# Cross-attention on one core: a new order of the correction, normalisation and addition steps beside the score and value matmuls

## The chip, the cores and the metric

One core of a Trainium2 chip. The metric is the device time of one execution in microseconds (us), the median of three runs; lower is better. TensorE (PE) multiplies, ScalarE (ACT) does exponentials and copies out of PSUM, VectorE (DVE) does maxima, reciprocals and additions, GpSimd (POOL) does additions and splits between SBUF buffers, SyncE (SP) issues the DMAs. The engines run their own queues in order and wait for each other by semaphores.

## The reference

Two batches of 512 queries and 1024 keys, width 256, 16 heads of 64, all float32:

```
qh, kh, vh = q @ W_qs, k @ W_ks, v @ W_vs            (16 heads of 64)
attn = softmax(qh . kh / 8)
out  = (attn . vh) @ fc_w + fc_b
x    = out + residual
result = (x - mean(x)) * rsqrt(var(x) + 1e-5) * ln_g + ln_b
```

## The kernel before

Heads are worked in pairs; a **phase** n (0 to 15, about 25 us each) is one pair of one batch, eight pairs per batch. `PENULT` is phase 14 and `LAST` is 15. To keep float32 precision with faster matmuls, operands are split into a high and a low part (`q_hi` and `q_lo`, and so on) and three products are added.

In a phase the keys come in eight chunks of 128, numbered c = 8n to 8n+7. For each chunk PE computes the scores into one of two PSUM buffers `st` (`scores`, line 636), on top of the row maxima that ACT (`seed_scores`, 868) or, for the first four chunks of phases 14 and 15, PE itself (`begin_scores`, 619, from `negrow`) has put there. ACT takes the exponential into one of four `probs` buffers (`exps`, 858). PE multiplies by the values into `heads` (`times_v`, 651). The chunks' exponentials are also summed elementwise into `ksum` by seven additions a phase, "add kt" for kt = 1 to 7 (`add_chunk`): on POOL in phases 0 to 13 (line 424), on DVE in phases 14 and 15 (line 1074). `exps` of chunk c waits until the addition of chunk c-4 has read its buffer. After the seventh addition PE sums over the partitions (`denominators`, 660).

While phase n runs, its neighbours are finished and prepared. Pair n-1: ACT keeps the heads (`keep_heads`, 831) and the denominators (`keep_denominators`, 837), DVE makes the reciprocals (`reciprocals`, 1046 to 1053: transpose, reciprocal, transpose). Pair n-2: POOL multiplies (`normalise`, 430, writing `o_norm`), ACT rounds to the high part (`heads_hi`, 841), POOL makes the low part (`heads_lo`, 435, writing `o_lo`), PE projects (`project_out`, 689, three products a tile, waits for `o_lo`) and DVE adds to `y` (`add_y`, 1086). Pair n+2 and n+3: PE projects new keys (562) and queries; ACT writes `k_hi` (818), DVE writes `k_lo` (972), and the first `times_v` of the phase waits for that `k_lo`, since both use the PSUM bank `heads`. PE also takes maxima sweeps for phase n+1 (597), which DVE reduces (990, 997); `join_max`, `turn_max` and `widen_max` put them together, and for phases 14 and 15 `mask_max` (1035) writes `negrow`.

The result of batch 0 is complete after phase 9. Its row statistics (DVE, 1093 and 1097) and `deviation` (POOL, 440 and 442: two small instructions per row tile) are done in phases 10 and 11, two of the four tiles in each, and POOL scales the tiles in phase 14 (`scale_first`, 447, 450 and 452).

The end: the last three pairs' projections go into PSUM accumulators that `set_base` (ACT, 852) has filled with `y`. Pairs 13 and 14 are added by `add_pair` (PE, 671: three products a tile), which waits for `o_lo` of its pair, pair 15 by `add_last_heads` (PE, 678) from `o_norm` that DVE writes tile by tile (`normalise_last`, 1063; it waits until `o_lo` of pair 14 is there, since `o_norm` is overwritten). Then DVE does the layer norm of four tiles, and each is stored.

The order of every engine's queue is written out by hand in the loops over n, and the listing shows them.

Of the kernel before, what the change touches and what calls it, by code (L numbers as in the profile page):

```python
# [6 lines left out]
ALU = mybir.AluOpType  # L7
# [38 lines left out]
def asks(n):  # L46

    return n + 3 if n + 3 < PHASES else None
# [106 lines left out]
def build(nc, x, ctx_in, W_qs, W_ks, W_vs, fc_w, fc_b, ln_g, ln_b, out):  # L155
    stack = ExitStack()
    with stack:
# [218 lines left out]
        def _(eng):  # L376
# [8 lines left out]
            def split_wqk(n):  # L385
                eng.wait_ge(wqk_in, 32 * (n + 1))
                hi, lo = wqk[n % 2]
                eng.tensor_copy(hi[:, :, :, :], wqk_raw[:, :, :, :]).then_inc(wqk_hi, 1)
                eng.wait_ge(wqk_hi, n + 1)
                eng.tensor_tensor(lo[:, :, :, :], wqk_raw[:, :, :, :], hi[:, :, :, :].bitcast(F32),  # L390
                                  ALU.subtract).then_inc(wqk_split, 1)
# [74 lines left out]
            for n in range(PHASES):  # L466
                if 2 <= n < LAST:
                    normalise(n - 2)
                if n == PENULT:
                    heads_lo(n - 2)  # L470
                    split_wo(n - 1)
                    scale_first(0)
                    scale_first(1)
                    normalise(n - 1)
                    scale_first(2)
                    scale_first(3)
                if n % 2 == 0 and n // 2 + 1 < GROUPS:
                    eng.wait_ge(aux_done, USE["v", n // 2, QT - 1] + 1)
                    split_wv(n // 2 + 1)
                if n < PENULT:  # L480
                    add_chunk(n, 1)
                if n + 3 < PHASES:
                    eng.wait_ge(aux_done, projected(("k", n + 1, 1)))
                    split_wqk(n + 3)
                if n < PENULT:
                    add_chunk(n, 2)
                    add_chunk(n, 3)
                if n >= 2 and n != PENULT:
                    heads_lo(n - 2)
                if n and n != PENULT:  # L490
                    split_wo(n - 1)
                if n == 2:
                    start_y(1)
                if n < PENULT:
                    for kt in range(4, KT):
                        add_chunk(n, kt)
                if n in (PAIRS + 2, PAIRS + 3):
                    deviation(2 * (n - PAIRS - 2))
                    deviation(2 * (n - PAIRS - 2) + 1)
            normalise(LAST - 1)  # L500
            heads_lo(LAST - 1)
            for t in range(QT, B * QT):
                deviation(t)
# [2 lines left out]
        def _(eng):  # L506
# [279 lines left out]
            times_v(KT * PHASES - 2)  # L786
            denominators(LAST)
            times_v(KT * PHASES - 1)
            for n in (LAST - 2, LAST - 1):
                add_pair(n, 0)  # L790
                add_pair(n, 1)
            add_last_heads(0)
            add_last_heads(1)
            for t in range(2, QT):
                add_pair(LAST - 2, t)
                add_pair(LAST - 1, t)
                add_last_heads(t)

        @block.scalar
        def _(eng):  # L800
# [84 lines left out]
            for n in range(PHASES):  # L885
# [14 lines left out]
                if n == 0:  # L900
                    k_hi(2, 0)
                seed_scores(c + 3)
                if n == 0:
                    k_hi(2, 1)
                elif prepares(n):
                    k_hi(n + 2, 0)
                    k_hi(n + 2, 1)
# [1 line left out]
                exps(c + 3)  # L909
                seed_scores(c + 4)  # L910
                seed_scores(c + 5)
                if 2 <= n < PENULT:
                    heads_hi(n - 2)
                if n:
                    keep_denominators(n - 1)
                exps(c + 4)
# [30 lines left out]
        def _(eng):  # L947
# [118 lines left out]
            def add_chunk(n, kt):  # L1066
# [4 lines left out]
                if kt > 1:  # L1071
# [2 lines left out]
                nc.vector.tensor_tensor(ksum[n % 2][:, :, :], left[:, :, :], probs[c % 4][:, :, :],  # L1074
                                        ALU.add).then_inc(ksum_last, 1)

            def add_y(n, half):
                key = ("out", n, half)
                b = n // PAIRS
                eng.wait_ge(aux_done, USE[key] + 1)  # L1080
                if n % PAIRS == 0:
                    eng.wait_ge(y_init, b + 1)
                else:
                    eng.wait_ge(y_done, 2 * (n - 1) + half + 1)
                tiles = y[:, b * QT + 2 * half:b * QT + 2 * half + 2, :]
                nc.vector.tensor_tensor(tiles, bank(key)[:, :].rearrange("p (t d) -> p t d", d=D), tiles,  # L1086
                                        ALU.add).then_inc(y_done, 1)
# [39 lines left out]
            for n in range(PHASES):  # L1127
# [36 lines left out]
                        widen_max(n + 1)  # L1164
                if n == PENULT:
                    adds(2, 2)
                if n in (PAIRS + 2, PAIRS + 3):
                    for t in (2 * (n - PAIRS - 2), 2 * (n - PAIRS - 2) + 1):
                        row_statistics(t)
                        row_moments(t)  # L1170
                swept(("left", 2), ("right", 2))
                if n == 0:
                    join_max(1)
# [7 lines left out]
                if n == 1:  # L1181
                    turn_lo(1, 0)
                    turn_lo(1, 1)
                if n and not asks(n):
                    reciprocals(n - 1)
                adds(4, 2)
                if n >= 2 and n < LAST:
                    add_y(n - 2, 0)
                    add_y(n - 2, 1)
                if n == PENULT:  # L1190
                    mask_max(LAST)
                swept(("left", 3), ("right", 3))
                adds(6, 2)
                swept(("extra", 3))
                if n and asks(n):
                    reciprocals(n - 1)
# [32 lines left out]
```

## Time and profile before

| | us |
|---|---|
| median of 3 runs | 434.65 (434.59 to 435.05) |
| the profiled execution: its time | 435.07 |
| the profiled execution: its span | 433.3 |
| PE busy | 417.8 (96%) |
| POOL busy | 362.5 (84%) |
| ACT busy | 312.0 (72%) |
| DVE busy | 279.1 (64%) |
| granted PE clock, mean | 0.996 of full |

The span is the stretch from the first to the last instruction; 1.8 us of the execution's time lie around it. The share of an engine is a mean over all phases: PE is dense through phases 1 to 14, and in the last 30 us the work passes from PE to ACT, DVE and back.

### The profile page before, as it was taken

The numbers are of one execution on the slowest core, as the hardware profiler recorded it, in microseconds if no ns is written. First come the engines' busy times: TensorE is split into PE (matmuls) and PEld (weight loads), VectorE is DVE, ScalarE is ACT, GpSimd is POOL, SyncE is SP. The second block draws the span as 40 slices with busy tenths as digits, with TensorE's granted clock in tenths as the row PEclk, the third lists the DMA queues.
The fourth block names the chain that finished last, engine by engine and source line by source line (L and its number), as shares of the span: only waits on it lengthen the run. The fifth ranks groups of instructions, "written<-read, shape, count | busy, mean of one in ns | idle before, by whom it ended". The sixth has DMA issues, their size and how long they took to land.

```text
span 433.3 us, 7323 instructions
## 1 busy us (share of the span) xinstructions
PE 417.8 (96%) x2687; PEld 266.1 (61%) x2687; DVE 279.1 (64%) x396; ACT 312.0 (72%) x386; POOL 362.5 (84%) x245
## 2 busy tenths in 40 slices
PE   5999999999999999999999999999999999999984
PEld 4675666556686665767666666766656576654423
DVE  2767565656657575665657566576665557769787
ACT  3347686877868868786887878688787868758760
POOL 4608678799989989799897999799998998989952
PEclk9999999999999999999999999999999999999998
DMA  6730203011030101202030110302012010201011
GB/s 213 210 96 16 76 3 110 1 51 38 3 109 2 64 25 50 62 2 86 2 95 18 50 39 3 109 2 65 24 52 61 5 61 2 64 0 64 1 62 48
DMA packets 19651, 22.10 MB, mean 51 GB/s; under 512 B 3488, under 2 KB 16672, under 8 KB 19616
## 3 DMA queue, kind: packets, MB, share of 16 engines
q1 hardware_dynamic: 19328, 20.58, 15.1%
q10 hardware_dynamic: 288, 1.05, 0.6%
q8 instruction: 22, 0.36, 0.3%
q14 instruction: 13, 0.11, 0.1%
HBM read 20.32 MB, written 1.31 MB: 50 GB/s over the span
## 4 chain that ended last, share of the span: by engine, by line
PE 89%; DVE 5%; issue 2%; DMA 1%; ACT 1%; POOL 0%; POOLq 0%; SPq 0%; DVEq 0%
PE heads L651 25%; PE st L636 20%; PE aux L578 10%; PE aux L597 9%; PE aux L532 7%; PE aux L562 5%; PE heads L562 4%; PE aux L689 3%; PE aux L660 3%; DVE ksum L1074 2%; DMA wqk_raw<-in_L_xattn_W_ks 1%; PE heads L532 1%; DVE y L1086 1%; PE aux L523 1%; DVE piece L990 1%
## 5 line engine op out<-in xcount | busy, mean ns | idle before, releaser
L424 POOL TENSOR_TENSOR ksum<-ksum,probs 128x1024 f32<-128x1024 f32 x84 | 200.3, 2385 | 27.9 <-ACT probs L858 21.5
L858 ACT ACTIVATE probs<-st 128x1024 f32<-128x1024 f32 x128 | 124.4, 1026 | 40.7 <-PE st L636 40.7
L651 PE MATMUL heads<-probs,v 128*64 128x512 f32 x512 | 118.7, 600 | 0.1
L868 ACT ACTIVATE st<-seed 128x1024 f32<-128x1024 f32 x118 | 118.0, 1037 | 0.0
L997 DVE TENSOR_REDUCE piece<-aux 128x1 f32<-128x512 f32 x100 | 64.4, 686 | 66.0 <-PE aux L597 65.9
L990 DVE TENSOR_REDUCE piece<-aux 128x2 f32<-128x1024 f32 x70 | 85.7, 1224 | 27.8 <-PE aux L597 27.8
L651 PEld LDWEIGHTS heads<-probs,v 128*64 128x64 f32 x512 | 33.4, 136 | 64.0 <-issue 55.5
L597 PE MATMUL aux<-k_hi,q_hi 64*128 64x512 f32 x240 | 54.1, 442 | 0.6 <-DVE y L1086 0.2
L636 PE MATMUL st<-q_hi,k_hi 64*128 64x512 f32 x256 | 51.9, 395 | 0.4 <-ACT st L868 0.4
L636 PE MATMUL st<-q_lo,k_hi 64*128 64x512 f32 x256 | 51.2, 389 | 0.0
L636 PE MATMUL st<-q_hi,k_lo 64*128 64x512 f32 x256 | 51.1, 388 | 0.0
L597 PEld LDWEIGHTS aux<-k_hi,q_hi 64*128 64x128 f32 x240 | 23.3, 183 | 36.1 <-issue 23.6
L424 POOL TENSOR_TENSOR ksum<-probs 128x1024 f32<-128x1024 f32 x14 | 33.6, 2402 | 3.4 <-ACT probs L858 3.4
L824 ACT ACTIVATE v<-aux 128x512 f32<-128x512 f32 x32 | 19.2, 600 | 19.0 <-PE aux L578 19.0
L636 PEld LDWEIGHTS st<-q_hi,k_hi 64*128 64x128 f32 x256 | 24.9, 185 | 7.2 <-ACT st L868 4.7
L636 PEld LDWEIGHTS st<-q_lo,k_hi 64*128 64x128 f32 x256 | 24.9, 184 | 4.8
L636 PEld LDWEIGHTS st<-q_hi,k_lo 64*128 64x128 f32 x256 | 24.9, 184 | 4.5
L1086 DVE TENSOR_TENSOR y<-aux,y 128x512 f32<-128x512 f32 x26 | 17.7, 688 | 15.4 <-PE aux L689 15.2
L578 PE MATMUL aux<-wv_hi,cT_hi 128*128 128x256 f32 x128 | 27.4, 295 | 0.0
L578 PE MATMUL aux<-wv_hi,cT_lo 128*128 128x256 f32 x128 | 25.7, 282 | 0.0
L578 PE MATMUL aux<-wv_lo,cT_hi 128*128 128x256 f32 x128 | 25.7, 282 | 0.0
L435 POOL TENSOR_TENSOR o_lo<-o_norm,o_hi 128x512 fp32r<-128x512 f32 x15 | 20.6, 1371 | 3.2 <-ACT o_hi L841 3.2
(136 smaller groups left out, 714.8 us busy)
## 6 DMA issues: line engine op xcount, KB each, us to landing
seed<-maxima SPq DMA_DIRECT2D x16, 512.0 KB, 3.6
wqk_raw<-in_L_xattn_W_qs SPq DMA_DIRECT2D x16, 128.0 KB, 2.7
wqk_raw<-in_L_xattn_W_ks SPq DMA_DIRECT2D x16, 128.0 KB, 2.8
wv_raw<-in_L_xattn_W_vs SPq DMA_DIRECT2D x8, 256.0 KB, 3.5
wo_raw<-in_L_xattn_fc_w SPq DMA_DIRECT2D x16, 128.0 KB, 2.1
ctx_raw<-in_ctx SPq DMA_DIRECT2D x3, 512.0 KB, 5.7
y<-in_x ACTq DMA_DIRECT2D x1, 512.0 KB, 4.0
ctx_raw<-in_ctx ACTq DMA_DIRECT2D x1, 512.0 KB, 5.2
```

Source lines behind the costliest of these rows:

```text
L424: eng.tensor_tensor(ksum[n % 2][:, :, :], left[:, :, :], probs[c % 4][:, :, :], ALU.add).then_inc(ksum_done, 1)
L532: last = nc.tensor.matmul(to[:, :], wqk[n % 2][a][:, which, c, :], acts[b][:, c, at:at + 512], start=(i == 0 and c == 0), stop=(i == len(P ...
L562: done = nc.tensor.matmul(bank(("k", n, half))[:, :], wqk[n % 2][a][rows, 1, c, :], cT[b][rows, c, at:at + 512], start=first, stop=crossed ...
L578: last = nc.tensor.matmul(to[:, t * 2 * P:(t + 1) * 2 * P], cT[ap][:, c, at:at + P], wv[wp][:, c, :], start=(i == 0 and c == 0), stop=(i = ...
L597: last = nc.tensor.matmul(sweep_bank(s, head), qh[rows, qt * P:(qt + 1) * P], kh[rows, half * 512:(half + 1) * 512], start=True, stop=True)
L636: last = nc.tensor.matmul(st_bank(c % 2, head), left[rows, keys], right[rows, :], start=False, stop=left is kh and right is ql, skip_group ...
L651: last = nc.tensor.matmul(heads[head * DH:(head + 1) * DH, :], v[n // 2 % 2][:, kt, at:at + DH], probs[c % 4][:, head, :], start=(kt == 0) ...
L858: nc.scalar.activation(probs[c % 4][:, :, :], st[c % 2][:, :].rearrange("p (h q) -> p h q", h=2), ACT.Exp).then_inc(exp_done, 1)
L868: nc.scalar.activation(st[c % 2][:, :].rearrange("p (h q) -> p h q", h=2), seed[n % 2][:, :, :], ACT.Copy).then_inc(seeded, 1)
L990: nc.vector.tensor_reduce(piece[n % 2][:, half, :, qt], both.rearrange("p (h k) -> p h k", h=2), AX.X, ALU.max, negate=True).then_inc(piec ...
L997: nc.vector.tensor_reduce(piece[n % 2][:, half, head:head + 1, qt], sweep_bank(s, head), AX.X, ALU.max, negate=True).then_inc(piece_done, 1)
L1086: nc.vector.tensor_tensor(tiles, bank(key)[:, :].rearrange("p (t d) -> p t d", d=D), tiles, ALU.add).then_inc(y_done, 1)
```

## The change

Four things are moved, one is handed to another engine, and one is rearranged. No arithmetic is added or taken away.

1. **Phases 2 to 13:** `heads_hi(n-2)` on ACT goes from behind the seeds of chunks 4 and 5 to ahead of the two `k_hi` (before phase 14; phases 14 and 15 keep it where it was). `heads_lo(n-2)` on POOL goes from behind add 3 to ahead of add 2 (in phase 15 there are no additions on POOL, so nothing changes there).
2. **Batch 0's statistics:** one tile in each of phases 10 to 13, in place of two in each of 10 and 11, on DVE and on POOL.
3. **Phase 14, DVE:** additions 4 and 5 go from ahead of `add_y(12)` and `mask_max(15)` to behind them.
4. **Phase 15, DVE:** additions 4 and 5 go ahead of `reciprocals(14)`. The multiplication `normalise(14)` leaves POOL and is done by DVE behind addition 7 (`normalise_here`). POOL's `heads_lo(14)` has a new wait for addition 7.
5. **The end, PE:** all four tiles of pair 13 are added first, then for each tile pair 14 and pair 15. Before, pairs 13 and 14 were added for tiles 0 and 1, then pair 15 for them, then all three for tile 2 and for tile 3.

```diff
@@ POOL
+                if n >= 2 and n != PENULT:
+                    heads_lo(n - 2)
                 if n < PENULT:
                     add_chunk(n, 2)
                     add_chunk(n, 3)
-                if n >= 2 and n != PENULT:
-                    heads_lo(n - 2)
...
-                if n in (PAIRS + 2, PAIRS + 3):
-                    deviation(2 * (n - PAIRS - 2))
-                    deviation(2 * (n - PAIRS - 2) + 1)
-            normalise(LAST - 1)
+                if 0 <= n - PAIRS - 2 < QT:
+                    deviation(n - PAIRS - 2)
+            eng.wait_ge(ksum_last, 2 * ADDS)
             heads_lo(LAST - 1)
@@ PE
-            for n in (LAST - 2, LAST - 1):
-                add_pair(n, 0)
-                add_pair(n, 1)
-            add_last_heads(0)
-            add_last_heads(1)
-            for t in range(2, QT):
+            for t in range(QT):
                 add_pair(LAST - 2, t)
+            for t in range(QT):
                 add_pair(LAST - 1, t)
                 add_last_heads(t)
@@ ACT
                 seed_scores(c + 3)
+                if 2 <= n < PENULT:
+                    heads_hi(n - 2)
...
                     k_hi(n + 2, 0)
                     k_hi(n + 2, 1)
                 exps(c + 2)
                 exps(c + 3)
                 seed_scores(c + 4)
                 seed_scores(c + 5)
-                if 2 <= n < PENULT:
-                    heads_hi(n - 2)
@@ DVE
+            def normalise_here(n):
+                eng.wait_ge(heads_kept, n + 1)
+                eng.wait_ge(recip_done, n + 1)
+                eng.wait_ge(norm_done, n)
+                eng.wait_ge(o_lo, n)
+                nc.vector.tensor_tensor(o_norm[:, :], o_raw[n % 2][:, :], recip[:, :], ALU.mult).then_inc(norm_done, 1)
...
+                if n == LAST:
+                    adds(4, 2)
                 if n and not asks(n):
                     reciprocals(n - 1)
-                adds(4, 2)
                 if n >= 2 and n < LAST:
                     add_y(n - 2, 0)
                     add_y(n - 2, 1)
                 if n == PENULT:
                     mask_max(LAST)
+                    adds(4, 2)
                 swept(("left", 3), ("right", 3))
                 adds(6, 2)
+                if n == LAST:
+                    normalise_here(n - 1)
```

DVE's queue from the middle of phase 14 to the end of phase 15, before (`ksum<-probs` is addition 1 of a phase, the other `ksum` rows additions 2 to 7; `negrow` is `mask_max(15)`):

```order
L1074 TENSOR_TENSOR ksum<-ksum,probs 128x1024 x2
L1086 TENSOR_TENSOR y<-aux,y 128x512 x2
L1035 TENSOR_TENSOR negrow<-aux,mask 128x512
L1074 TENSOR_TENSOR ksum<-ksum,probs 128x1024 x2
L1074 TENSOR_TENSOR ksum<-probs 128x1024
L1074 TENSOR_TENSOR ksum<-ksum,probs 128x1024 x2
L1046 STREAM_TRANSPOSE ctx_raw<-ctx_raw 128x512
L1048 RECIPROCAL recip_few<-ctx_raw 128x16
L1053 STREAM_TRANSPOSE recip<-recip_few 128x512
L1074 TENSOR_TENSOR ksum<-ksum,probs 128x1024 x4
```

The same stretch of the changed kernel:

```order
L1088 TENSOR_TENSOR y<-aux,y 128x512 x2
L1030 TENSOR_TENSOR negrow<-aux,mask 128x512
L1069 TENSOR_TENSOR ksum<-ksum,probs 128x1024 x4
L1069 TENSOR_TENSOR ksum<-probs 128x1024
L1069 TENSOR_TENSOR ksum<-ksum,probs 128x1024 x4
L1041 STREAM_TRANSPOSE ctx_raw<-ctx_raw 128x512
L1043 RECIPROCAL recip_few<-ctx_raw 128x16
L1048 STREAM_TRANSPOSE recip<-recip_few 128x512
L1069 TENSOR_TENSOR ksum<-ksum,probs 128x1024 x2
L1077 TENSOR_TENSOR o_norm<-ctx_raw,recip 128x512
```

In phase 14 two additions have moved behind `negrow`; in phase 15 two have moved ahead of the three reciprocal rows, and the multiplication is new at the end.

POOL's queue in phase 12, before, from `normalise(10)` on, with the two `deviation` pairs of phase 11 ahead of it:

```order
L440 TENSOR_TENSOR rstd<-meanvar,eps 128x1
L442 TENSOR_TENSOR rstd<-rstd,power 128x1
L440 TENSOR_TENSOR rstd<-meanvar,eps 128x1
L442 TENSOR_TENSOR rstd<-rstd,power 128x1
L430 TENSOR_TENSOR o_norm<-ctx_raw,recip 128x512
L395 CAST wv_hi<-wv_raw 128x512
L397 TENSOR_TENSOR wv_lo<-wv_raw,wv_hi 128x512
L424 TENSOR_TENSOR ksum<-probs 128x1024
L388 CAST wqk_hi<-wqk_raw 128x512
L390 TENSOR_TENSOR wqk_lo<-wqk_raw,wqk_hi 128x512
L424 TENSOR_TENSOR ksum<-ksum,probs 128x1024 x2
L435 TENSOR_TENSOR o_lo<-o_norm,o_hi 128x512
```

And now:

```order
L440 TENSOR_TENSOR rstd<-meanvar,eps 128x1
L442 TENSOR_TENSOR rstd<-rstd,power 128x1
L430 TENSOR_TENSOR o_norm<-ctx_raw,recip 128x512
L395 CAST wv_hi<-wv_raw 128x512
L397 TENSOR_TENSOR wv_lo<-wv_raw,wv_hi 128x512
L424 TENSOR_TENSOR ksum<-probs 128x1024
L388 CAST wqk_hi<-wqk_raw 128x512
L390 TENSOR_TENSOR wqk_lo<-wqk_raw,wqk_hi 128x512
L435 TENSOR_TENSOR o_lo<-o_norm,o_hi 128x512
L424 TENSOR_TENSOR ksum<-ksum,probs 128x1024 x2
```

`o_lo` stands two additions and one `deviation` earlier.

PE's queue at the end of the changed kernel, from the second half of pair 13's tiles to pair 15's second tile (`aux` holds tiles 0 and 1, `st` tiles 2 and 3):

```order
L670 MATMUL st<-wo_hi,o_hi 128x256
L670 MATMUL st<-wo_lo,o_hi 128x256
L670 MATMUL st<-wo_hi,o_lo 128x256
L670 MATMUL aux<-wo_hi,o_hi 128x256
L670 MATMUL aux<-wo_lo,o_hi 128x256
L670 MATMUL aux<-wo_hi,o_lo 128x256
L677 MATMUL aux<-wo_raw,o_norm 128x256
L670 MATMUL aux<-wo_hi,o_hi 128x256
L670 MATMUL aux<-wo_lo,o_hi 128x256
L670 MATMUL aux<-wo_hi,o_lo 128x256
L677 MATMUL aux<-wo_raw,o_norm 128x256
```

Ahead of the first `aux<-wo_raw` (pair 15, tile 0) there were 12 matmuls of `add_pair`, and now there are 15: the four tiles of pair 13 and the first of pair 14.

## Rows read from the trace of the kernel before

**Rows 1.** The page: the chain that ended last, shares of the span by engine.

```profile
PE 89%; DVE 5%; issue 2%; DMA 1%; ACT 1%; POOL 0%; POOLq 0%; SPq 0%; DVEq 0%
```

**Rows 2.** Chain, last stretch, in time order: start us, us, what.

```profile
401.04 0.72 issue
...
420.73 1.08 PE aux L660 x4
...
422.66 1.56 PE aux L671 x12
...
424.83 0.45 DVE stats L1093
```

**Rows 3.** Chain, whole kernel: first scores behind the key projection, phases 11 to 13.

```profile
315.40 1.36 PE st L636 x12
...
340.44 1.36 PE st L636 x12
...
365.99 1.37 PE st L636 x12
```

**Rows 4.** Timelines, phase 12, POOL then PE: start, us, instruction [idle before].

```profile
350.50 1.29 POOL L435 TENSOR_TENSOR o_lo<-o_norm,o_hi 128x512 fp32r<-128x512 f32 x1
...
351.90 0.36 PE L689 MATMUL aux<-wo_hi,o_hi 128*128 128x256 f32 x1 [0.30 <-issue]
```

**Rows 5.** Timelines of ACT, DVE and PE's weight loads, phase 9.

```profile
262.95 1.98 ACT L868 ACTIVATE st<-seed 128x1024 f32<-128x1024 f32 x2
...
265.34 0.60 ACT L818 ACTIVATE k_hi<-heads 128x512 fp32r<-128x512 f32 x1 [0.41 <-PE aux L562]
...
265.98 0.69 DVE L972 TENSOR_TENSOR k_lo<-heads,k_hi 128x512 fp32r<-128x512 f32 x1 [0.72 <-ACT k_hi L818]
...
266.82 0.20 PEld L651 LDWEIGHTS heads<-probs,v 128*64 128x64 f32 x4 [0.35 <-issue]
...
268.12 2.00 ACT L868 ACTIVATE st<-seed 128x1024 f32<-128x1024 f32 x2
...
270.01 0.65 ACT L841 ACTIVATE o_hi<-o_norm 128x512 fp32r<-128x512 f32 x1
```

**Rows 6.** Timeline of POOL, phases 14 and 15.

```profile
401.67 2.21 POOL L447 TENSOR_SCALAR y<-y,meanvar,rstd 128x256 f32<-128x256 f32 x1
...
410.30 2.28 POOL L435 TENSOR_TENSOR o_lo<-o_norm,o_hi 128x512 fp32r<-128x512 f32 x1
...
413.00 0.73 POOL L407 TENSOR_TENSOR wo_lo<-wo_raw,wo_hi 128x256 fp32r<-128x256 f32 x1
...
413.69 2.27 POOL L430 TENSOR_TENSOR o_norm<-ctx_raw,recip 128x512 f32<-128x512 f32 x1
...
418.04 1.45 POOL L435 TENSOR_TENSOR o_lo<-o_norm,o_hi 128x512 fp32r<-128x512 f32 x1 [2.09 <-ACT o_hi L841]
```

**Rows 7.** Timeline of DVE, phases 14 and 15.

```profile
400.98 0.67 DVE L1035 TENSOR_TENSOR negrow<-aux,mask 128x512 fp32r<-128x512 f32 x1
...
402.89 1.40 DVE L1074 TENSOR_TENSOR ksum<-ksum,probs 128x1024 f32<-128x1024 f32 x1
...
411.65 0.71 DVE L1046 STREAM_TRANSPOSE ctx_raw<-ctx_raw 128x512 f32<-128x512 f32 x1 [0.22 <-ACT ctx_raw L837]
...
413.32 1.49 DVE L1074 TENSOR_TENSOR ksum<-ksum,probs 128x1024 f32<-128x1024 f32 x1
...
414.92 2.13 DVE L1074 TENSOR_TENSOR ksum<-ksum,probs 128x1024 f32<-128x1024 f32 x1
...
417.14 1.23 DVE L1074 TENSOR_TENSOR ksum<-ksum,probs 128x1024 f32<-128x1024 f32 x1
...
418.47 2.10 DVE L1074 TENSOR_TENSOR ksum<-ksum,probs 128x1024 f32<-128x1024 f32 x1
```

**Rows 8.** Timeline of ACT: exponential of phase 15's chunk 4.

```profile
411.49 1.03 ACT L858 ACTIVATE probs<-st 128x1024 f32<-128x1024 f32 x1
```

More of the change, by code:

```diff
@@ L1166, in _ @@
                     adds(2, 2)
[L1167 to L1170, printed above, removed]
+                if 0 <= n - PAIRS - 2 < QT:
+                    row_statistics(n - PAIRS - 2)
+                    row_moments(n - PAIRS - 2)
                 swept(("left", 2), ("right", 2))
```

## Prediction

> **What bounds the kernel now.** I read the page's chain first: PE holds 89% of it, DVE 5% [rows 1]. So most of what POOL, ACT and DVE do in phases 1 to 13 is covered, and an edit there is worth only what PE waits for. Then I read the chain in order of time for phases longer than their neighbours: phase 11 takes 340.44 - 315.40 = 25.04 us, phase 12 takes 365.99 - 340.44 = 25.55 [rows 3]. Last I read the end, where the chain leaves PE: an idle 0.72 us at 401.04, then from 411 to 421 DVE's additions, and behind them PE's denominators, the projections, and DVE's layer norm [rows 2].
>
> **Phase 12.** PE's first product of `project_out(10)` starts at 351.90 after idling, and POOL's `o_lo` ends at 350.50 + 1.29 = 351.79 [rows 4]. So PE waited for it, and the extra 0.51 us of the phase is this wait. The change puts `o_lo` ahead of two of POOL's additions and takes one `deviation` (two instructions on one element a partition) from ahead of it; one addition alone is worth more than the wait, since DVE, too, needs 1.23 us for one [rows 7]. Gain: **0.5 us**. Its cover is PE's dense work to 401, which starts 0.5 earlier with everything it feeds. Bounds: 0 (given back later) and 0.55.
>
> **The twelve earlier `heads_hi`.** ACT's seeds end at 264.93 in phase 9 and `k_hi` starts at 265.34, after 0.41 of idle. `heads_hi` takes 0.65, and where it stands now it starts at 270.01, 0.11 before the seeds ahead of it end (268.12 + 2.00) [rows 5]. So it would run from 264.82 to 265.47 and `k_hi` could start, overlapped in the same way, at 265.36 to 265.38: 0.04 late. Behind `k_hi` stands `k_lo`, which ends at 266.67, and PE's first value weights load at 266.82, 0.15 later [rows 5]. POOL's result is seen by PE's queue in phase 12 within 351.90 - 351.79 = 0.11 [rows 4], so at least 0.04 of slack is there. I take **0**. The bounds are a gain of 0 (no wait ends on the old place of `heads_hi`) and a loss of 0.04 x 12 = 0.5 if there is no slack. POOL's two additions behind `heads_lo` become 1.29 us later [rows 4]; the exponentials that wait for them (chunks 6 and 7) stand behind those of chunks 4 and 5, the projections and their copies, so nothing is paid. The spread statistics put one `deviation` more ahead of `normalise(12)` in phase 14: I let POOL run some 0.4 us later from there, an estimate, and say below where that would matter.
>
> **Phase 14: `mask_max(15)`.** It runs at 400.98 to 401.65 [rows 7], and PE's idle 0.72 ends with it [rows 2]. Ahead of it stand two additions of at least 1.23 each [rows 7]; without them it is done near 399.2. PE then goes on at 401.0 instead of 401.75: **0.75 us** earlier for PE and for ACT, whose exponentials and seeds of phase 15 follow one another closely up to chunk 4. DVE's queue is not shorter, only permuted; phase 14's addition 7 will be 1.5 to 2 us later (its two additions now meet more of POOL's work), at 406 or so, and the two waiting for it, the exponential of chunk 123 and the denominators of pair 14, come after 407 even when earlier. Covered.
>
> **What POOL and DVE cost each other.** Three pairs of rows have one pattern. POOL's split of `wo` ends at 413.73, the addition that began at 413.32 ends at 414.81. POOL's `normalise` ends at 415.96, the next addition at 417.05. `o_lo` ends at 419.49, the last addition at 420.57 [rows 6, 7]. Each time the addition ends 1.08 after POOL, and undisturbed it takes 1.23 [rows 7]. The same holds the other way: `normalise`, begun at 413.69, ended 1.15 after the addition's 414.81. So the two take turns, except that POOL's `scale_first` row at 401.67 ends at 403.88 and the addition begun at 402.89 ends at 404.29, only 0.41 later [rows 6, 7]: that instruction holds DVE up for a part of its time. The Trainium skill, "SBUF — State Buffer", section "Who interferes with whom", lets a DVE instruction with two SBUF inputs contend with a GpSimd one that reads SBUF, and whoever issues first has the port pair for the whole instruction. With three of the pairs the trace agrees; by that rule the addition of 402.89 would have ended near 405.0, and where 404.29 stands the measurement decides.
>
> **Phase 15, the additions.** Before, DVE idled until 411.65, did the reciprocals until 413.32 and four additions until 420.57: 7.25 us, of which 4 x 1.23 + 3 x 0.09 = 5.2 is work and 2.05 is waiting for POOL (0.25, 0.9, 0.9) [rows 7]. Now:
> - Chunk 4's exponential ended at 411.49 + 1.03 = 412.52 [rows 8]; 0.75 earlier is 411.8, and addition 4 could start there.
> - POOL's `o_lo` of pair 13 ended at 412.58 [rows 6] and I find it near 412.5 again (POOL's start 0.4 later, DVE's additions up to 0.75 earlier, the two taking turns). Addition 4 ends 1.08 behind it: 413.6. POOL's `wo` split takes its 0.65 turn: 414.2; addition 5: 415.3.
> - Reciprocals, 413.32 - 411.65 = 1.67: 417.0. The exponentials of chunks 6 and 7, 0.75 earlier with ACT, are ready by then. Additions 6 and 7, POOL now silent: 2 x 1.23 + 0.09 = 2.55, so the last ends at **419.5** instead of 420.57. Gain: **1.1 us**. The 0.75 of phase 14 is inside it, and of little use here: without it addition 4 would start at 412.6, and POOL holds it till 412.5 anyway.
> - Bounds: with no turn lost, 411.8 + 5.2 + 1.67 = 418.7, a gain of 1.9; with one more POOL instruction of 1.15 in the way, a loss of 0.1.
>
> **The end.** The last addition ended at 420.57 and layer norm began at 424.83 [rows 2]. Ahead of the first product of pair 15 there are now 15 and not 12 matmuls of `add_pair`: 12 took 1.56 of the chain, and three more cost 1.56 x 3/12 = **0.4 us lost** [rows 2]. It is paid only once, since DVE's 1.5 us a tile covers PE from then on. Does `o_lo` of pair 14 come in time? Counted from the last addition: DVE's product 0.65 (half the width of an addition), ACT's rounding 0.65 [rows 5], POOL 1.29 [rows 4], handovers 0.15: 2.75 behind it. The reciprocals of pair 15, whose product overwrites `o_norm` and so waits for it, end 420.73 + 1.08 + 1.67 - 420.57 = 2.9 behind it [rows 2, 7], and PE needs it 422.66 + 1.56 - 420.57 = 3.65 behind it [rows 2]. Both are later, so nothing is lost. DVE's product is hidden under PE's denominators.
>
> **Sum.** -0.5 (phase 12) -1.1 (additions) +0.4 (three products) = -1.2 us. The profiled execution took 435.07, which makes 433.9 of it; it was 0.4 above the median of 434.65, which I start from: **433.4 us**.
>
> **The rivals.**
> - *Phase 12's gain doesn't arrive.* Phase 12's 0.5 is shared by PE and all that it feeds, but POOL is busy without a break from phase 14's middle to 413.7 [rows 6] and gets the `deviation` more. If its lateness sets addition 4, the 0.5 is given back: 433.9. For it: addition 4 waits for POOL in my sum. Against: POOL's tail starts from the high part that ACT hands it in phase 14, which comes 0.5 earlier with PE.
> - *The additions gain nothing.* POOL and DVE meet once more in phase 15 and the last addition stays at 420.6: -0.5 + 0.4, 434.5.
> - *`o_lo` of pair 14 is late.* The chain DVE, ACT, POOL now starts only behind the last addition. If the reciprocals' two transposes (0.71 each [rows 7]) hold POOL up, it comes 4.2 behind, and layer norm starts 0.5 to 0.9 later: 434.1. Against it: POOL's `o_lo` of pair 13 ran beside the transpose at 411.65 and still ended where the addition alone would put it [rows 6, 7].
> - *Slower: `k_hi`.* Should `heads_hi` delay `k_hi`, `k_lo` and with it PE's first value matmul by more than 0.1 us in each of 12 phases, it outweighs the 1.2; at 0.2 (half of `heads_hi`'s price after the idle 0.41) it costs 2.4: 435.8. For: PE loads 0.15 after `k_lo` in every phase. Against: the idle 0.41 is there in each.
> - *`scale_first` holds additions up for all its time.* Three such instructions stand between 401 and 409 in POOL's queue; each would delay the addition behind it by its remaining 0.7 (1.1 less 0.4), and if one of these reaches `o_lo` of pair 13 and addition 4, the time is 434.1. Against: the addition of 402.89 [rows 7]. This is what the Trainium skill's rule ("SBUF — State Buffer", "Who interferes with whom", above) would do here.
> - *It does more than it says:* the port is free when addition 4 comes: 432.6.
>
> **Chances.** Forecast 0.50 (433.0 to 433.8); phase 12 given back 0.13; no gain in the additions 0.10; `o_lo` late 0.07; `scale_first` 0.03; slower by `k_hi` 0.07; free port 0.10. A measurement of this kernel can tell about 0.2%, 0.87 us, from no change. Faster by more (below 433.78): the forecast nearly whole, the free port and a little of the others, 0.61. Within: 0.32. Slower: 0.07. The range takes in the bounds of the additions (432.6) and the case that they gain nothing (434.6): 8 in 10.
>
> **What would show it.** Phase 12 as long as phase 11 (25.04). `k_hi` 0.04 later against PE, phases 2 to 11 as long as before. No idle of PE at the start of phase 15. Addition 4 starting near 411.3 (less 0.5), ending behind POOL; the last addition at 419.0; no POOL work beside additions 6 and 7; 4.7 instead of 4.26 us from there to the layer norm. I'm wrong if phases 2 to 11 grow, or if PE waits for the new `o_lo` at the end.

## The result, and the profile after

| | before | changed |
|---|---|---|
| median of 5 runs, us | 434.70 (434.59 to 435.46) | 432.69 (432.35 to 432.85) |
| ratio to before | | 0.9949 (95%: 0.9936 to 0.9961) |
| profiled execution: span, us | 433.3 | 430.6 |

The change makes the kernel faster by 0.51% (0.39 to 0.64%), 2.0 us by the medians and 2.2 by the ratio. The forecast was 1.2 us: the sign was right and the size was well short.

The page's first line and its chain, which answers to [rows 1]:

```profile
span 430.6 us, 7325 instructions
...
PE 89%; DVE 5%; issue 2%; ACT 2%; DMA 1%; POOL 0%; POOLq 0%; SPq 0%; DVEq 0%
```

Almost nothing has moved at this level (ACT 2% in place of 1%). The two spans differ by 2.7 us, more than the times do. The chain, in order of time, shows why. The first scores of the whole program, before and then changed; and, of the changed kernel, the rows that answer to [rows 3], the first scores behind the key projections of phases 11, 12 and 13:

```profile
28.68 0.70 PE st L636 x6
```

```profile
27.99 0.69 PE st L635 x6
...
314.71 1.36 PE st L635 x11
...
339.75 1.38 PE st L635 x12
...
364.80 1.36 PE st L635 x12
```

Phase 11 takes 25.04 us as before, and phase 12 takes 25.05 in place of 25.55: the first half microsecond. But phase 11 already begins 0.69 us earlier than before (314.71 against 315.40), and that is the start of the program, ahead of all that was changed: the first scores of all stand in phase 0, the change touches nothing ahead of phase 2, and they already come 0.69 earlier (27.99 against 28.68). In the experiments below the row of phase 11 stands anywhere between 314.58 and 315.60. I therefore count from the **mark**, the first scores behind phase 13's key projection: 365.99 before [rows 3], 364.80 here. From the mark to the layer norm it was 424.83 - 365.99 = 58.84 us [rows 2, 3], and it is now 422.11 - 364.80 = 57.31. That is 1.53 us; with phase 12 it makes 2.03.

The chain's last stretch, which answers to [rows 2] (start us, us, what):

```profile
399.80 0.43 PE st L618 x2
...
409.49 1.04 ACT probs L853
410.56 1.66 DVE ksum L1069
...
412.31 1.23 DVE ksum L1069
...
415.12 1.19 DVE ksum L1069
...
416.41 1.24 DVE ksum L1069
...
417.78 1.08 PE aux L659 x4
...
419.72 0.90 PE aux L670 x6
...
421.64 0.45 PE aux L677 x2
422.11 0.44 DVE stats L1095
```

The idle 0.72 at the start of phase 15 is gone. Additions 4 and 5 (410.56 and 412.31) come first, then the reciprocals, then additions 6 and 7, undisturbed at 1.19 and 1.24. DVE's timeline has the same two pairs, and answers to [rows 7]:

```profile
410.56 2.98 DVE L1069 TENSOR_TENSOR ksum<-ksum,probs 128x1024 f32<-128x1024 f32 x2 [1.28 <-ACT probs L853]
...
415.12 2.51 DVE L1069 TENSOR_TENSOR ksum<-ksum,probs 128x1024 f32<-128x1024 f32 x2
```

The chain counts 0.02 more to the end of an addition than the timeline does, so I take the timeline on both sides. The last addition ends at 415.12 + 2.51 = 417.63, which is 52.83 behind the mark; before it was 420.57 - 365.99 = 54.58. So the additions gained **1.75**, and the way from there to the layer norm lost 0.22 (4.48 against 4.26).

POOL's timeline beside the additions, which answers to [rows 6]:

```profile
409.85 1.27 POOL L435 TENSOR_TENSOR o_lo<-o_norm,o_hi 128x512 fp32r<-128x512 f32 x1
411.08 1.39 POOL L405 CAST wo_hi<-wo_raw 128x256 fp32r<-128x256 f32 x1
412.55 1.59 POOL L407 TENSOR_TENSOR wo_lo<-wo_raw,wo_hi 128x256 fp32r<-128x256 f32 x1
419.05 1.28 POOL L435 TENSOR_TENSOR o_lo<-o_norm,o_hi 128x512 fp32r<-128x512 f32 x1 [4.90 <-ACT o_hi L836]
```

The low part of pair 13 (L435) ends at 411.12, and addition 4 (410.56 + 1.66 = 412.22) ends 1.10 later, close to the 1.08 of the prediction's three pairs. Then POOL's cast (L405, 0.40 when alone) takes 1.39: it waited for addition 4 and ended 0.25 behind it. The split behind it (L407, 0.73 alone) waited in its turn for addition 5. The last L435 is pair 14's low part; it ends 2.70 behind the last addition (2.75 forecast).

### The profile page after: what moved, and what is told of

Read it like the earlier page. It is cut to its first block, busy times and chain, and to the rows that moved or that the text cites. A ratio compares the mean times of both kernels' runs of the same rounds, so it can differ in the third digit from the quotient of the medians.

```text
span 430.6 us, 7325 instructions
## 1 busy us (share of the span) xinstructions
PE 416.7 (97%) x2687; PEld 265.9 (62%) x2687; DVE 279.2 (65%) x397; ACT 311.0 (72%) x386; POOL 361.5 (84%) x244
## 4 chain that ended last, share of the span: by engine, by line
PE 89%; DVE 5%; issue 2%; ACT 2%; DMA 1%; POOL 0%; POOLq 0%; SPq 0%; DVEq 0%
PE heads L650 25%; PE st L635 20%; PE aux L577 10%; PE aux L596 9%; PE aux L531 7%; PE aux L561 5%; PE heads L561 4%; PE aux L688 3%; PE aux L659 3%; DVE ksum L1069 1%; DMA wqk_raw<-in_L_xattn_W_ks 1%; PE heads L531 1%; DVE y L1088 1%; DVE piece L985 1%; PE aux L522 1%
## 5 line engine op out<-in xcount | busy, mean ns | idle before, releaser
L435 POOL TENSOR_TENSOR o_lo<-o_norm,o_hi 128x512 fp32r<-128x512 f32 x15 | 19.2, 1279 | 5.6 <-ACT o_hi L836 5.6
```

## The experiments

All counts from the mark are taken from one profile of each kernel, in the same way: the chain's row of the mark, the end of the last addition by DVE's timeline, and the first `bn_stats` of the end.

| kernel | phase 12 | mark to last addition | mark to layer norm | ratio to before (95%) |
|---|---|---|---|---|
| before | 25.55 | 54.58 | 58.84 | 1 |
| changed | 25.05 | 52.83 | 57.31 | 0.9949 (0.9936 to 0.9961) |
| e1: before + statistics spread | 25.02 | 54.85 | 59.10 | 0.9998 (0.9988 to 1.0008) |
| e2: before + earlier `heads_hi`, `heads_lo` | 25.06 | 54.57 | 58.82 | 0.9993 (0.9984 to 1.0002) |
| e11: before + phase 14's order | 25.52 | 53.85 | 58.09 | 0.9978 (0.9970 to 0.9987) |
| e3: changed, phase 14's order undone | 25.03 | 54.02 | 58.49 | 0.9981 (0.9972 to 0.9990) |
| e4: changed, reciprocals first | 25.03 | 52.28 | 56.75 | 0.9942 (0.9930 to 0.9955) |
| e6: changed, product of pair 14 on POOL | 25.02 | 53.69 | 58.17 | 0.9970 (0.9958 to 0.9982) |
| e9: changed, `wo` split held back | 25.05 | 52.80 | 57.27 | 0.9949 (0.9935 to 0.9963) |
| e5: changed, old order of the end | 25.02 | 52.81 | 57.06 | 0.9947 (0.9933 to 0.9962) |
| e10: e4 + e5, statistics as before | 25.07 | 52.27 | 56.53 | 0.9932 (0.9919 to 0.9944) |
| e12: e10 + `set_base(0)` late | 25.04 | 52.34 | 56.59 | 0.9939 (0.9924 to 0.9954) |

The intervals reach 0.1 to 0.15% (0.4 to 0.65 us) to either side. The counts from the mark, though there is only one profile behind each, agree to 0.02 us where nothing on the way was changed: the last addition at 52.83 and 52.81 in the changed kernel and e5, at 54.58 and 54.57 in the kernel before and e2. So the verdicts rest on the counts, and the ratios bear them out as far as they reach.

### Who frees phase 12: e1 and e2

e1 spreads the statistics of batch 0 and changes nothing else. POOL's half of the edit is shown; DVE's moves `row_statistics` and `row_moments` in the same way.

```diff
-                if n in (PAIRS + 2, PAIRS + 3):
-                    deviation(2 * (n - PAIRS - 2))
-                    deviation(2 * (n - PAIRS - 2) + 1)
+                if 0 <= n - PAIRS - 2 < QT:
+                    deviation(n - PAIRS - 2)
```

> The kernel before with the statistics of batch 0 spread over phases 10 to 13 (part 2) and nothing else. Theory: in phase 12 PE waited 0.5 us for the low part of pair 10, which was late because two deviations (0.78 us on GpSimd) stood ahead of it in phase 11. Moving them alone makes it 0.4 to 0.8 us earlier: phase 12, from one k_hi to the next, comes down from 25.54 to 25.05 or 25.15, and about 0.4 to 0.5 us of the whole time goes. Rival: the wait is set by the two additions ahead of the low part, and the spread alone leaves phase 12 at 25.5 or so, the time unchanged.

e2 moves `heads_hi` and `heads_lo` in phases 2 to 13 and changes nothing else.

```diff
+                if n >= 2 and n != PENULT:
+                    heads_lo(n - 2)
                 if n < PENULT:
                     add_chunk(n, 2)
                     add_chunk(n, 3)
-                if n >= 2 and n != PENULT:
-                    heads_lo(n - 2)
...
                 seed_scores(c + 3)
+                if 2 <= n < PENULT:
+                    heads_hi(n - 2)
...
                 seed_scores(c + 5)
-                if 2 <= n < PENULT:
-                    heads_hi(n - 2)
```

> The kernel before with the earlier rounding of the heads on ScalarE and the earlier low part on GpSimd in phases 2 to 13 (part 1) and nothing else. Theory: phase 12 comes down to 25.05, as in the whole change; phases 6 to 11 stay at 25.02 to 25.06 each, since k_hi is at most 0.04 us later and k_lo had slack; the whole time falls by 0.5 us. Rival (the slower one of the prediction): each of 12 phases is longer by some hundredths to 0.2 us, and 0.5 us or more is given back.

The chain of e1, the marks of phases 12 and 13 and PE's idle at the start of phase 15, and then of e2, phases 11 to 13:

```profile
340.41 1.36 PE st L635 x10
...
365.43 1.36 PE st L635 x10
...
400.48 0.99 issue
```

```profile
314.72 1.36 PE st L636 x11
...
339.76 1.38 PE st L636 x12
...
364.82 1.37 PE st L636 x12
```

Either edit alone brings phase 12 to 25.02 and 25.06, so either takes the whole wait away, and together they give no more than one. In e2 phase 11 is 25.04 long, as before. The ten phases ahead of it, from the first scores behind phase 1's key projection on, take 314.72 - 61.71 = 253.01 in e2 and 315.40 - 62.45 = 252.95 before; over all kernels they take 252.91 to 253.12 with the earlier `heads_hi` and 252.95 to 253.16 without. So the earlier `heads_hi` cost nothing that can be seen, and the slower rival falls. From the mark on, e2 is the kernel before (58.82 against 58.84). Its time (0.9993, 0.9984 to 1.0002) can be told neither from no change nor from the expected 0.5 us less; what shows the 0.5 is the phase.

From the mark on, e1 is not the kernel before: it loses 0.26. By my reading its extra `deviation` in front of `normalise(12)` makes POOL later through phase 14, DVE's additions with it, and so `mask_max(15)`, on which PE waits in the old order. The rows go that way, though no run isolates it: POOL's first `scale_first` starts 390.77 - 365.43 = 25.34 behind the mark in place of 390.89 - 365.99 = 24.90, `mask_max(15)` 35.26 in place of 34.99, and PE's idle is 0.99 and not 0.72 [rows 2, 7]. Half of what e1 gains in phase 12 is given back in phase 14, and its time can't be told from no change (0.9998); the 0.4 to 0.5 us that were expected of it did not come. In the prediction's sum this loss stood at nothing; in the new order it is nothing: e4 with the spread statistics and e10 without them have the last addition at 52.28 and 52.27.

### Phase 14's order: e3 and e11

e3 is the changed kernel with additions 4 and 5 of phase 14 ahead of `add_y(12)` and `mask_max(15)` again; e11 is the kernel before with part 3 of the change alone.

```diff
                 if n and not asks(n):
                     reciprocals(n - 1)
+                if n == PENULT:
+                    adds(4, 2)
                 if n >= 2 and n < LAST:
                     add_y(n - 2, 0)
                     add_y(n - 2, 1)
                 if n == PENULT:
                     mask_max(LAST)
-                    adds(4, 2)
```

> The changed kernel without part 3: in phase 14 additions 4 and 5 stand ahead of add_y(12) and mask_max(15) again. TensorE's idle 0.7 us at the start of phase 15 comes back. Theory of the prediction: ScalarE gets 0.8 us later, but addition 4 waits for GpSimd's low part of pair 13 anyway, so the last addition comes 0 to 0.3 us later than in the changed kernel and the time rises by that. Rival: the 0.8 us of TensorE and ScalarE pass through to the last addition in full, and the time rises by 0.8 us.

> The kernel before with part 3 alone: in phase 14 additions 4 and 5 go behind add_y(12) and mask_max(15). In the old order of phase 15 the reciprocals of pair 14 stand first, and behind them four additions that meet three pieces of GpSimd's work. Theory, formed after the removal of part 3 from the changed kernel cost 1.2 us: GpSimd's own work of phases 14 and 15 moves with VectorE's additions, because the two take turns, so ScalarE's 0.8 us pass through: the exponentials of phase 15 come 0.8 us earlier and the last addition 0.7 to 1.2 us earlier. Rival, the prediction's: GpSimd's queue stands fixed, and the last addition comes less than 0.3 us earlier. Phase 12 stays at 25.54 in both.

In e3 the last addition comes 1.19 later behind the mark than in the changed kernel, and the layer norm 1.18. Four views of e3 follow: the mark in the chain; ACT's timeline, phase 15's chunk 4; DVE's, additions 4 to 7; POOL's, the low part of pair 13 and the cast and the split of `wo`:

```profile
364.98 1.36 PE st L635 x12
```

```profile
410.73 1.94 ACT L853 ACTIVATE probs<-st 128x1024 f32<-128x1024 f32 x2
```

```profile
411.79 1.44 DVE L1069 TENSOR_TENSOR ksum<-ksum,probs 128x1024 f32<-128x1024 f32 x1 [1.13 <-ACT probs L853]
...
413.34 1.56 DVE L1069 TENSOR_TENSOR ksum<-ksum,probs 128x1024 f32<-128x1024 f32 x1
...
416.49 2.51 DVE L1069 TENSOR_TENSOR ksum<-ksum,probs 128x1024 f32<-128x1024 f32 x2
```

```profile
409.53 2.28 POOL L435 TENSOR_TENSOR o_lo<-o_norm,o_hi 128x512 fp32r<-128x512 f32 x1
...
411.76 0.39 POOL L405 CAST wo_hi<-wo_raw 128x256 fp32r<-128x256 f32 x1
412.23 1.59 POOL L407 TENSOR_TENSOR wo_lo<-wo_raw,wo_hi 128x256 fp32r<-128x256 f32 x1
```

The exponential of chunk 4 begins 45.75 behind the mark, in the changed kernel 409.49 - 364.80 = 44.69: ScalarE is 1.06 later. Only 0.81 of this is what the order of phase 14 gave the changed kernel over the kernel before (411.49 - 365.99 = 45.50 [rows 8]). The other 0.25 is the loss that e1 shows, which comes back when part 3 is taken away. Addition 4 starts right when that exponential is done (411.76), so here it waits for ACT.

My claim that POOL would hold addition 4 in any case, so that phase 14's 0.75 us would be "of little use here", took POOL's queue as fixed, and it is not. POOL's low part of pair 13 ends at 409.53 + 2.28 = 411.81, which is 46.83 behind the mark; in the changed kernel it was 46.32. That is 0.51 of the 1.19. The rest lies in who gets the next turn. In e3 the cast is just ahead of addition 4 and the split just ahead of addition 5; in the changed kernel each stands behind its addition. From the end of the low part to the end of addition 5 it is 414.90 - 411.81 = 3.09 in e3 and 413.54 - 411.12 = 2.42 in the changed kernel, which is 0.67.

e11 finds a gain alone, too: chunk 4's exponential is 0.78 earlier than before (410.06 - 365.34 = 44.72 against 45.50) and the last addition 0.73 (53.85 against 54.58), with all else old. DVE's timeline of e11, its last four additions:

```profile
411.88 2.87 DVE L1074 TENSOR_TENSOR ksum<-ksum,probs 128x1024 f32<-128x1024 f32 x2
415.11 4.08 DVE L1074 TENSOR_TENSOR ksum<-ksum,probs 128x1024 f32<-128x1024 f32 x2 [0.35 <-ACT probs L858]
```

POOL's timeline of e11, the product and the low part of pair 14:

```profile
413.63 2.26 POOL L430 TENSOR_TENSOR o_norm<-ctx_raw,recip 128x512 f32<-128x512 f32 x1
...
416.63 1.47 POOL L435 TENSOR_TENSOR o_lo<-o_norm,o_hi 128x512 fp32r<-128x512 f32 x1 [0.74 <-ACT o_hi L841]
```

The product and the low part of pair 14 now stand beside additions 6 and 7, which take 4.08 together where 2.51 is their undisturbed price. So phase 14's order is worth 0.7 alone and 1.2 in the whole change. Of the difference, 0.25 is the loss by the spread statistics that it hides there (the 1.06 against 0.81 of ScalarE above).

### Phase 15: e4, e6 and e9

e4 puts the reciprocals of pair 14 ahead of additions 4 and 5 again and leaves the product on DVE.

```diff
-                if n == LAST:
-                    adds(4, 2)
                 if n and not asks(n):
                     reciprocals(n - 1)
+                if n == LAST:
+                    adds(4, 2)
```

> The changed kernel with the reciprocals of pair 14 ahead of additions 4 and 5 of phase 15 again (that piece of part 4 undone), the product of pair 14 still on VectorE behind addition 7. Theory of the prediction: the order of additions and reciprocals brings the gain of part 4, so the last addition should come about 1 us later. Rival, formed from the changed kernel's trace: VectorE idles 1.3 us before addition 4, and addition 4 then still waits 0.5 us for GpSimd. The reciprocals (1.65 us) fit in that hole once the denominators are kept; the last addition then comes 0.5 us earlier than in the changed kernel, and the gain of part 4 was all due to the product that left GpSimd.

The mark in the chain of e4:

```profile
365.65 1.36 PE st L635 x12
```

DVE's timeline of e4, the first transpose of the reciprocals' step, and additions 4 and 5, 6 and 7:

```profile
410.48 0.71 DVE L1041 STREAM_TRANSPOSE ctx_raw<-ctx_raw 128x512 f32<-128x512 f32 x1 [0.37 <-ACT ctx_raw L832]
...
412.15 2.91 DVE L1069 TENSOR_TENSOR ksum<-ksum,probs 128x1024 f32<-128x1024 f32 x2
415.37 2.56 DVE L1069 TENSOR_TENSOR ksum<-ksum,probs 128x1024 f32<-128x1024 f32 x2 [0.32 <-ACT probs L853]
```

The last addition is at 52.28, 0.55 earlier than in the changed kernel. The reciprocals run from 410.48 to 412.1, in a hole in which the changed kernel's DVE idles for the exponential and then waits for POOL. Addition 6 here waits 0.32 for its exponential: ACT has become the bound. So in the changed kernel the reordering half of part 4 loses 0.55 us, and the other half carries it. The prediction's theory of this experiment, that the order brings the gain, is wrong, and its rival is right.

e6 gives the product and the low part of pair 14 back to POOL, and keeps the order.

```diff
-            eng.wait_ge(ksum_last, 2 * ADDS)
+            normalise(LAST - 1)
             heads_lo(LAST - 1)
...
-                if n == LAST:
-                    normalise_here(n - 1)
```

> The changed kernel with the product of pair 14 and its low part on GpSimd as before (no product on VectorE, no wait for addition 7), all else as changed. Theory: the product and the low part take turns with additions 6 and 7, which cost 1.25 us each undisturbed: the product starts beside addition 6 or ahead of it and costs 0.9 to 1.1 us, the low part waits for ScalarE's rounding and falls behind addition 7 or costs a part of it. The last addition comes 0.9 to 1.9 us later, the time rises by as much. Rival: additions 6 and 7 hardly meet it and the time rises by less than 0.3 us.

POOL's timeline of e6, the product of pair 14:

```profile
415.41 2.09 POOL L430 TENSOR_TENSOR o_norm<-ctx_raw,recip 128x512 f32<-128x512 f32 x1 [1.21 <-DVE recip L1048]
```

DVE's timeline of e6, additions 6 and 7:

```profile
415.19 3.39 DVE L1069 TENSOR_TENSOR ksum<-ksum,probs 128x1024 f32<-128x1024 f32 x2
```

The last addition is 0.86 later (53.69), just short of the 0.9 to 1.9 that were expected: the product (1.28 alone, 2.09 here) waits for addition 6 and addition 7 waits for it, so that the two take 3.39 and not 2.51. The low part of pair 14 meets no addition any more. What DVE saves by taking the 0.69 us product itself is one turn of POOL's. The two halves of part 4 are not independent: with the product on POOL the last addition is at 53.69 with additions 4 and 5 first (e6) and at 53.85 with the reciprocals first (e11, which has the old parts 1, 2 and 5 besides). Only once the product has left POOL does the order cost 0.55.

e9 holds POOL's split of `wo` back until addition 5 is done.

```diff
+                if n == LAST:
+                    eng.wait_ge(ksum_last, ADDS + 5)
                 if n and n != PENULT:
                     split_wo(n - 1)
```

> The changed kernel with GpSimd's split of the last output weights (wo of pair 14) held back until addition 5 of phase 15. The prediction charged 0.65 us for this split between additions 4 and 5. Theory of the prediction: taking it away from there brings addition 5, and the end, 0.65 us earlier. Rival, from the changed kernel's trace: the cast ahead of the split waited for addition 4, so that addition 5 had the port before the split; the split costs nothing there, and the last addition stays where it is, within 0.1 us.

POOL's timeline of e9, the cast of `wo`:

```profile
414.06 0.40 POOL L405 CAST wo_hi<-wo_raw 128x256 fp32r<-128x256 f32 x1 [2.48 <-DVE ksum L1071]
```

DVE's timeline of e9, additions 4 and 5:

```profile
411.04 2.95 DVE L1071 TENSOR_TENSOR ksum<-ksum,probs 128x1024 f32<-128x1024 f32 x2 [1.29 <-ACT probs L855]
```

Additions 4 and 5 take 2.95 together with the split gone from them, and 2.98 in the changed kernel. So the turn of 0.65 that the prediction charged for it between addition 4 and addition 5 is not there. The rival is right.

### The end: e5

e5 is the changed kernel with PE's old order of the end.

```diff
-            for t in range(QT):
+            for n in (LAST - 2, LAST - 1):
+                add_pair(n, 0)
+                add_pair(n, 1)
+            add_last_heads(0)
+            add_last_heads(1)
+            for t in range(2, QT):
                 add_pair(LAST - 2, t)
-            for t in range(QT):
                 add_pair(LAST - 1, t)
                 add_last_heads(t)
```

> The changed kernel with TensorE's order of the end as before (part 5 undone): pairs 13 and 14 for tiles 0 and 1, then pair 15. Theory: the low part of pair 14 ends 2.70 us behind the last addition in the changed kernel, and TensorE asks for it 2.07 + 0.69 = 2.76 behind it in the old order, so nothing waits; 12 matmuls and not 15 stand ahead of pair 15's first product, and the layer norm starts 4.25 us behind the last addition in place of 4.48. The time falls by 0.2 us. Rival: TensorE waits for the low part (by 0.1 to 1 us), and the time stays or rises; that is what the new order would be for.

The mark in the chain of e5:

```profile
364.62 1.36 PE st L635 x12
```

DVE's timeline of e5, the first statistics of the layer norm:

```profile
421.68 0.43 DVE L1099 BATCH_NORM_STATS2 stats<-aux 128x6 f32<-128x256 f32 x1 [0.26 <-PE aux L677]
```

The layer norm starts 57.06 behind the mark and 4.25 behind the last addition, as before the change: 0.25 earlier than in the changed kernel. The new order costs a quarter of a microsecond, and the low part for which it would make room is not late.

### A version that is faster than both: e10, and e12

e10 is the changed kernel with the edits of e4 and e5 and with the statistics two tiles a phase as before.

> A version put together from the experiments so far: the changed kernel with pair 14's reciprocals ahead of additions 4 and 5 again, with TensorE's old order of the end, and with the statistics of batch 0 two tiles a phase as before. Theory: the last addition as with the reciprocals first (0.55 us earlier than in the changed kernel, from the last key projection), the layer norm 4.25 us behind it instead of 4.48, and the spread statistics worth nothing: 0.8 us less than the changed kernel, 2.3 to 2.4 us less than the kernel before from that key projection on, and 0.5 in phase 12. Rival: the low part of pair 14 comes too late for the old order, or phase 12 needs the spread statistics, and up to 0.5 us is lost.

The mark in the chain of e10:

```profile
364.94 1.37 PE st L636 x12
```

DVE's timeline of e10, additions 6 and 7 and the first statistics of the layer norm:

```profile
414.66 2.55 DVE L1074 TENSOR_TENSOR ksum<-ksum,probs 128x1024 f32<-128x1024 f32 x2 [0.34 <-ACT probs L858]
...
421.47 0.43 DVE L1100 BATCH_NORM_STATS2 stats<-aux 128x6 f32<-128x256 f32 x1 [0.26 <-PE aux L678]
```

It takes 431.73 us (431.48 to 432.67), the ratio is 0.9932 (0.9919 to 0.9944). From the mark to the layer norm it is 56.53, 2.31 less than before and 0.78 less than the changed kernel, as expected, and phase 12 is 25.07 without the spread statistics. By the ratios alone its lead over the changed kernel is not certain, as the intervals overlap; the counts from the mark show it.

e12 adds to e10 a later place for `set_base(0)` on ACT; both `set_base` now stand ahead of `heads_hi(14)`.

```diff
-                if n == LAST:
-                    set_base(0)
...
                 if n == LAST:
-                    heads_hi(n - 1)
+                    set_base(0)
                     set_base(1)
+                    heads_hi(n - 1)
```

> The combined version (reciprocals first, old order of the end, statistics two tiles a phase) with set_base(0) of phase 15 moved on ScalarE from ahead of chunk 2's exponential (0.52 us there) to behind chunk 7's. Theory: the additions 6 and 7 now wait for the exponentials, so ScalarE's chain sets the end, but TensorE's scores bind it too; 0 to 0.1 us is gained. Rival: ScalarE alone binds and 0.5 us is gained.

ACT's timeline of e12, the exponentials from chunk 2 and from chunk 4 on:

```profile
405.01 1.94 ACT L858 ACTIVATE probs<-st 128x1024 f32<-128x1024 f32 x2
...
409.54 1.95 ACT L858 ACTIVATE probs<-st 128x1024 f32<-128x1024 f32 x2 [0.21 <-PE st L636]
```

Nothing is gained (56.59 against 56.53). Chunk 2's exponential starts 0.29 earlier: 405.01 - 364.80 = 40.21 behind the mark, in e10 405.44 - 364.94 = 40.50. By chunk 4 the gain is gone (44.74 against 44.68): its exponential now waits 0.21 for PE's scores. So there it is PE that binds, as the theory said.

## Why the prediction was too small

- **Phase 12, -0.5.** Right: 0.50 measured, and it arrived at the end, so the rival that it would be given back fell. That either of two edits gives it was not said.
- **The twelve earlier `heads_hi`, 0.** Right within 0.1 to 0.2 us over ten phases (e2). The slower rival had no part in it.
- **The `deviation` moved to phase 13, 0.** Right for the whole change, but only through part 3; alone it costs 0.26 (e1).
- **Phase 14, 0.75 for PE and ACT.** Right: against the kernel before, the exponential of chunk 4 is 0.81 us earlier in the changed kernel and 0.78 in e11. Against e3 it is 1.06, as the edit also hides the loss by the spread statistics.
- **Phase 15, the additions, 1.1.** This is the step that failed: 1.75 measured. The working held POOL's queue fixed and placed the last addition at 419.5 - 365.99 = 53.5 behind the mark; it ended at 52.83. Its lines part from the trace in three places.
  - "POOL's `o_lo` of pair 13 ended at 412.58 ... and I find it near 412.5 again", 46.5 behind the mark: it came at 46.3, 0.2 earlier, since POOL moved forward with DVE's additions.
  - "POOL's `wo` split takes its 0.65 turn: 414.2; addition 5: 415.3", 1.7 behind the end of addition 4: it was 413.54 - 412.22 = 1.32, 0.4 less. The cast, which the working left out, waited for addition 4 and ended only 0.25 behind it, and the split then found addition 5 ahead of it. Without cast and split (e9) it is no faster, so they cost nothing there.
  - Reciprocals and additions 6 and 7, 1.67 + 2.55 = 4.2: it was 417.63 - 413.54 = 4.09, 0.1 less.

  Together that is the 0.67 that was missing. And "the 0.75 of phase 14 is ... of little use here" is refuted: without it the last addition is 1.19 later (e3), and alone it brings 0.73 (e11).
- **Where the gain of part 4 comes from.** The sum took it as one term. Taken out of the changed kernel piece by piece it is a gain of 0.86 (the product off POOL, e6) and a loss of 0.55 (the reciprocals behind, e4).
- **The end, +0.4.** Sign right, 0.2 to 0.25 measured (e5); this is the other part of the miss. The three matmuls cost what was said: in the chain `add_pair` takes 421.64 - 419.72 = 1.92 in place of 1.56 [rows 2]. The step behind them to the layer norm got shorter by 0.14 (422.11 - 421.64 = 0.47 in place of 424.83 - 424.22 = 0.61). By my reading that is because one tile's product of pair 15 stands there and not two; no run isolates it. The low part of pair 14 was in time, so that rival fell.
- **The rule on the port.** The Trainium skill, "SBUF — State Buffer", "Who interferes with whom", names two SBUF inputs as what makes a DVE instruction contend with a GpSimd one that reads SBUF. By that POOL's cast, one SBUF input, contends with an addition too, and the trace agrees: 1.39 in place of 0.40 beside addition 4. The working gave a turn to the split and none to the cast ahead of it. The rival built on a whole-time hold of `scale_first` gave 434.1 and fell with the result.
- **The free port, 432.6.** The measured 432.69 lies next to this rival's number, but that is chance: its condition does not hold. The port was not free when addition 4 came; the addition began at 410.56, waited for POOL's `o_lo` until 411.12 and took 1.66 in place of 1.23.

## What to carry to other kernels

When two engines take turns at a port, their queues are coupled: compute what an edit does with both moving, in turns, and don't hold one of them fixed as "in the way anyway". A gain in front of such a stretch passes through it, and which of two waiting instructions gets the next turn is worth as much as half an addition (0.67 us for the cast and the split in e3, where an addition takes 1.23). And split a bundle of edits before judging it: this one, faster by 2.0 us, carried two pieces that cost 0.55 and 0.25.

## What was not expected of the hardware

- POOL's cast of 128x256 float32 in SBUF took 0.40 us alone (e9) and 1.39 beside a DVE addition of two SBUF inputs, and in e3 addition 4, begun 0.03 behind the cast, ended 1.08 behind the cast's end: the cast waits for an addition and holds one up, as the two-input instructions do.
- The start of the program, ahead of all edits, differs by 1.0 us between profiles (phase 11's first scores at 314.58 in e5 and at 315.60 in e4, rows of which stand below), while the 50 us behind the mark repeat to 0.02 from kernel to kernel where nothing there was changed. A count between two rows of the same profile tells edits of 0.1 us apart, which the times of five to eleven runs do not.

The first scores of phase 11 in the chain of e5:

```profile
314.58 1.36 PE st L635 x12
```

The same row in the chain of e4:

```profile
315.60 1.36 PE st L635 x12
```
